# A decay-attention stage whose next head's tables are made block by block over eight steps

## Chip, cores and metric

The kernel runs on one core of a Trainium2 chip. The metric is the device time of one execution in microseconds. The engines are TensorE (PE in the profile, its weight loads PEld), VectorE (DVE), ScalarE (ACT), GpSimd (POOL) and SyncE (SP, which issues the DMAs). They run their own instruction streams and meet at semaphores.

## The reference

Eight layers run over x, 8 x 512 tokens of 128 channels, each added to x after a layer norm: causal attention with rotary positions, an expert layer, the decay attention, the expert layer again, grouped attention, another expert layer, bilinear attention and that expert layer again. Only the decay attention is touched. Cut to what matters, for each of 16 heads and each of 8 sequences:

```python
E = exp(clip(-mu * |t_i - t_j|, -30, 0))          # one table for a head
V = sigma / (2 mu) * (1 - E*E) + (eta + gamma)    # one table for a head
maha = max(qn_i + E*E * kn_j - 2 * E * s_ij, 0) / V
logits = coef * log1p(maha / nu) - 0.5 * DH * log(V)     # then causal mask
A = softmax(logits);  out = A @ v
```

E and V depend on the head and on the distance alone, so the kernel computes them once for a head and uses them for its eight sequences. So do the sines and cosines that turn queries and keys.

## The kernel before

`stage_decay` works on one item, a head and a sequence, at a time: 16 heads x 8 sequences are 128 items. T is 512, and of the 512 x 512 scores only the lower triangle is made, as four blocks of 128 queries: block 3 has 512 columns, block 2 has 384, block 1 has 256 and block 0 has 128, 1280 columns in all. `BLOCKS` is (3, 2, 1, 0), `part(tile, i)` is a block's place in a tile.

`pipeline(eng, step)` writes the same loop on each engine: two heads unrolled (16 steps) ahead, a hardware loop of six turns of which each is two heads (so five returns to its start), two heads behind, and four steps of tail. Step n is written with its item's place m in the unrolled loop, head h and sequence b (0 to 7, called the step's number below). A step works on several items at once: item n + 1 or n + 2 is projected and turned, item n is scored, items n - 1 to n - 4 go through maxima, exponentials, transposes, values and the output. The order within a step is written out by hand for each engine, and each engine runs in order, so a wait on an instruction holds everything behind it.

On VectorE a step is: the reciprocal of row sums, `rotate_queries` of n + 1 (two multiplies that read the projection's banks, L1571 and L1574, and free them for TensorE), `key_terms`, `decay`, `clamp` of n, `logits` of n - 1 (L1620, reads `l_tab`), `rotate_keys` of n + 2, `maxima` of n - 1 (L1626), then the table work of the next head if there is any.

On ScalarE a step is: `exponentials` of n - 2 (with a table load), the squares of the keys (L1729), the copy of the values, two copies of transposed probabilities, the key norms (L1744, which wait for a product of TensorE that needs the squares of the keys), the squares of the queries, a third copy, a table load and the logarithm of n (L1753), the scaling of outputs (L1775), and the query norms (L1748), the last instruction of a step.

On TensorE a step is: two query projections (L1459), the values' projection (L1453, which waits for VectorE's L1571), `values` of n - 3 (L1505), transposes, the key projection, the key norms' product (L1457), transposes, `scores` of n + 1, and the query norms (L1468).

On GpSimd a step is: the addition of the queries' halves (L1884), the addition of outputs to x (L1911), the key decays `g` (L1902, four), the addition of the keys' halves (L1892); in steps 6, 7, 0, 1 and 2 of a head it also makes two instructions each of the next heads' `angle`.

The tables of head h + 1 are made while head h runs, in these places:

- step 3, VectorE, `fold_angles`: the angle is clamped (L1640) and folded (L1641); the two shifts are copied (L1643, two columns); `z`, the scaled distances, is made (L1646) when the previous head's `e_tab` is made.
- step 4, ScalarE: `decays`, four exponentials of `z` into the blocks of `e_tab` (L1794), behind the step's exponentials; `decay_squares` (L1800) ahead of the key norms; `variances` (L1804) and `phases`, a sine and a cosine with a table load (L1785, L1786), behind the third copy.
- step 5, ScalarE: `log_variances` (L1811), behind the step's logarithm.
- step 6, VectorE: `additive`, four operations (L1652) that make the blocks of `l_tab` from the logarithm `lnv` and the mask, behind the maxima.

The tables `e_tab`, `l_tab`, `vnu`, `sin`, `cos` and `shift` have two places each, one for each parity of the head. `z`, `lnv`, `angle` and `folded` have one.

Of the kernel before, what the change touches and what calls it, by code (L numbers as in the profile page):

```python
# [29 lines left out]
def ds(start, size):  # L30
    return bass.ds(start, size)
# [1230 lines left out]
def stage_decay(core, w):  # L1262
# [27 lines left out]
             "t_full", "pt_free_0", "pt_free_1", "y_full", "recip_done", "scaled_done", "x_done",  # L1290
             "angle_made", "angle_ready", "phase_ready", "z_ready", "squares_ready", "etab_ready", "epacked_ready",
             "v_ready", "lnv_ready", "tables_ready", "var_ready", "rstd_ready", "xn_ready", "turned", "taken",
# [31 lines left out]
    with ExitStack() as ctx:  # L1324
# [44 lines left out]
        def part(tile, i):  # L1369

            return tile[:, START[i]:START[i] + WIDTH[i]]
# [190 lines left out]
        def _(dve):  # L1562
# [73 lines left out]

            def fold_angles(t, p):
                table_chain.at(t * TABLE_STEPS)
                dve.wait_ge(S["angle_made"], t + 1)
                count_table(nc.vector.tensor_scalar(angle[:, :], angle[:, :], BOUND, -BOUND, ALU.min, ALU.max))  # L1640
                nc.vector.scalar_tensor_tensor(folded[:, :], angle[:, :], -1.0, angle[:, :], ALU.mult, ALU.max).then_inc(S["angle_ready"], 1)  # L1641

                nc.vector.tensor_copy(shift[:, p, :], shifts[:, :, ds(t, 1)].rearrange("p s a -> p (s a)"))  # L1643

                wait(dve, "etab_ready", t)
                nc.vector.tensor_scalar(z[:, :], dist[:, :], neg_mu[:, ds(t, 1)], -30.0, ALU.mult, ALU.max).then_inc(S["z_ready"], 1)  # L1646

            def additive(t, p):

                dve.wait_ge(S["lnv_ready"], t + 1)  # L1650
                for i in BLOCKS:
                    last = nc.vector.scalar_tensor_tensor(part(l_tab[:, p], i), lnv[:, T - WIDTH[i]:T], lnv_coef[:, ds(t, 1)],  # L1652
                                                          mask[:, T - WIDTH[i]:T], ALU.mult, ALU.add)
                last.then_inc(S["tables_ready"], 1)

            def step(n, m, h, b):
                if exists(n - 3):
                    sums(*item_of(n, m, h, b, -3)[:2])
                if exists(n + 1):
                    rotate_queries(at(n, 0), *item_of(n, m, h, b, 1))  # L1660
                if exists(n):
                    if b == 0:
                        dve.wait_ge(S["v_ready"], h + 1)
                    key_terms(n, m)
                    decay(n, m, h, b)
                    clamp(n, m)
                if exists(n - 1):
                    logits(*item_of(n, m, h, b, -1))
                if exists(n + 2):
                    rotate_keys(at(n, 3), *item_of(n, m, h, b, 2))  # L1670
                if exists(n - 1):
                    maxima(*item_of(n, m, h, b, -1)[:2])
                if tables_wanted(h):
                    if b == 3:
                        fold_angles(h + 1, 1 - parity(m))
                    if b == 6:
                        additive(h + 1, 1 - parity(m))

# [24 lines left out]

            const(nc.vector.scalar_tensor_tensor(dist[:, :], dist[:, :], -1.0, dist[:, :], ALU.mult, ALU.max))
            fold_angles(0, 0)
            additive(0, 0)
            rotate_keys(ahead(0), 0, 0, 0, 0)
# [12 lines left out]
        def _(act):  # L1720
# [66 lines left out]

            def decays(t, p):

                act.wait_ge(S["z_ready"], t + 1)  # L1790
                wait(act, "clamp_done", (t - 1) * (B * 4))
                wait(act, "g_ready", (t - 1) * B)
                for i in BLOCKS:
                    last = nc.scalar.activation(part(e_tab[:, p], i), z[:, T - WIDTH[i]:T], ACT.Exp)  # L1794
                last.then_inc(S["etab_ready"], 1)

            def decay_squares(t, p):
                act.wait_ge(S["etab_ready"], t + 1)
                wait(act, "lnv_ready", t)
                nc.scalar.activation(vnu[:, p, :], e_tab[:, p, FULL:TOTAL], ACT.Square).then_inc(S["squares_ready"], 1)  # L1800
# [12 lines left out]
            def step(n, m, h, b):  # L1813
                wanted, p = tables_wanted(h), 1 - parity(m)
                nxt, old = item_of(n, m, h, b, 1), item_of(n, m, h, b, -2)
                if exists(n - 2):
                    exponentials(*old[:2])
                if wanted and b == 4:
                    decays(h + 1, p)
                if exists(n + 1):  # L1820
                    squares(*nxt[:2], 0)
                    take(at(n, 2), "v", *nxt)
                if exists(n - 2):
                    take_turned(*old[:2], 0)
                    take_turned(*old[:2], 1)
                if wanted and b == 4:
                    decay_squares(h + 1, p)
# [3 lines left out]
                if exists(n - 2):  # L1831
                    take_turned(*old[:2], 2)
                if wanted and b == 4:
                    variances(h + 1, p)
                    phases(h + 1, p)
                if exists(n):
                    log(n, m)
                if wanted and b == 5:
                    log_variances(h + 1, p)
# [21 lines left out]
            phases(0, 0)  # L1861
            decays(0, 0)
            decay_squares(0, 0)
# [242 lines left out]
```

## Time and profile before

| | us |
|---|---|
| median of 3 runs | 5072.96 (5064.14 to 5084.22) |
| the profiled execution | 5079.85 |
| its span | 5077.8 |

| engine | busy us over the span | share |
|---|---|---|
| TensorE, matmuls | 4330.7 | 85% |
| VectorE | 3317.8 | 65% |
| ScalarE | 2462.3 | 48% |
| GpSimd | 1531.9 | 30% |

The shares are averages over stages with different limits. The decay stage is the stretch from about 780 to 2400 us. Times in the rows below are microseconds from the start of the span. The rows of head 3 stand for the others: its steps 3 to 7 and the turn of the hardware loop behind it.

### The profile page before, as it was taken

Reading aid. Unit: us, or ns where it says so; the run is one execution under the profiler, and the core shown is the slowest. Engines: PE = TensorE matmul, PEld = TensorE weight load, DVE = VectorE, ACT = ScalarE, POOL = GpSimd, SP = SyncE. Lnnn points to the kernel's source line nnn. Section 1 sums busy time; section 2 is a strip of 40 time slices with the busy share of each in tenths; the row PEclk is TensorE's granted clock in tenths of the full one; section 3 lists DMA queues with packets and bytes.
Section 4 is the critical chain, followed back from the end, with each engine's and each line's share of the span. In section 5 each row is a group of like instructions: output and inputs, shape, how many; then the busy total and the mean of one; then the engine's idle time right before and its main releaser. Section 6 shows DMA issues by size and latency. Waiting matters only on the chain. (4 is left out here: it accounts for less than half of the span.)

```text
span 5077.8 us, 78409 instructions
## 1 busy us (share of the span) xinstructions
PE 4330.7 (85%) x25509; PEld 2604.1 (51%) x25552; DVE 3317.8 (65%) x6405; ACT 2462.3 (48%) x4446; POOL 1531.9 (30%) x1428
## 2 busy tenths in 40 slices
PE   3888767998999889988658988899996888799998
PEld 1444555666666666666533333455553222265655
DVE  4666467998889888998556666343444877644443
ACT  1433306999999988999003333222221655522221
POOL 2222005776667666765123332000001111000000
PEclk9989888999999999999769999899997999999999
DMA  2222101111111101110111111100001222110000
GB/s 58 49 42 41 45 16 36 25 23 24 23 25 26 24 22 26 25 23 18 46 43 49 51 34 40 43 5 3 4 2 32 48 41 35 21 40 5 2 4 17
DMA packets 129104, 144.38 MB, mean 28 GB/s; under 512 B 15896, under 2 KB 99036, under 8 KB 128736
## 3 DMA queue, kind: packets, MB, share of 16 engines
q1 hardware_dynamic: 128752, 139.90, 11.7%
q8 instruction: 196, 3.21, 0.3%
q14 instruction: 156, 1.28, 0.1%
HBM read 69.07 MB, written 22.54 MB: 18 GB/s over the span
## 5 line engine op out<-in xcount | busy, mean ns | idle before, releaser
L792 ACT ACTIVATE probs<-score_bank 128x1024 f32<-128x1024 f32 (+1 forms) x576 | 563.6, 978 | 822.4 <-PE score_bank L671 821.1
L926 DVE TENSOR_REDUCE maxima<-max_bank 128x2 f32<-128x1024 f32 (+2 forms) x576 | 667.5, 1161 | 410.1 <-PE max_bank L631 409.7
L1184 ACT ACTIVATE silu<-gate_bank 128x512 f32<-128x512 f32 (+1 forms) x432 | 257.2, 596 | 925.7 <-PE up_bank L1126 925.7
L126 POOL TENSOR_TENSOR rstd<-var_eps,minus_half 128x4 f32<-128x4 f32 x72 | 72.7, 1010 | 1881.5 <-DVE var_eps L121 1881.5
L1204 DVE TENSOR_TENSOR hidden<-up_bank,silu 128x512 f32<-128x512 f32 (+1 forms) x432 | 296.5, 689 | 476.2 <-ACT silu L1184 467.9
L1902 POOL TENSOR_TENSOR g<-knorm,e_tab 128x512 f32<-128x512 f32 (+3 forms) x512 | 448.0, 909 | 370.0 <-ACT knorm L1744 370.0
L1125 PE MATMUL gate_bank<-xcur,wg 128*128 128x512 f32 (+1 forms) x864 | 460.0, 615 | 47.7 <-DVE hidden L1204 43.3
L1215 DVE SCALAR_TENSOR_TENSOR x<-down_bank,gates,x 128x128 f32 (+1 forms) x1088 | 306.5, 344 | 251.4 <-PE down_bank L1111 211.9
L1126 PE MATMUL up_bank<-xcur,wu 128*128 128x512 f32 (+1 forms) x864 | 454.0, 608 | 0.0
L1111 PEld LDWEIGHTS down_bank<-wd,hidden 128*128 128x128 f32 (+1 forms) x3456 | 406.0, 191 | 64.7 <-issue 64.7
L686 PE MATMUL out_bank<-probs,v 128*32 128x256 f32 (+2 forms) x4352 | 423.8, 405 | 0.9 <-ACT probs L792 0.5
L671 PE MATMUL score_bank<-q,k 64*128 64x512 bf16 (+2 forms) x1504 | 306.6, 369 | 125.7 <-DVE maxima L926 57.8
L1459 PE MATMUL proj_bank<-xT,pack 128*128 128x512 f32 x768 | 388.3, 615 | 22.3 <-issue 12.2
L1111 PE MATMUL down_bank<-wd,hidden 128*128 128x128 f32 (+1 forms) x3456 | 406.5, 274 | 0.0
L1505 PE MATMUL y_bank<-v,pT 128*128 128x128 f32 x2560 | 333.6, 290 | 48.0 <-ACT scaled L1775 48.0
L631 PE MATMUL max_bank<-k,q 62*128 62x512 bf16 (+3 forms) x1525 | 318.3, 375 | 44.3 <-DMA q<-v_scratch 20.5
L1505 PEld LDWEIGHTS y_bank<-v,pT 128*128 128x128 f32 x2560 | 321.6, 206 | 51.1 <-issue 51.1
L1479 PE MATMUL s_bank<-k,q 128*128 128x512 f32 (+3 forms) x1024 | 299.6, 435 | 4.2 <-POOL q L1884 2.6
L1759 ACT ACTIVATE u<-u,neg_max 128x512 f32<-128x512 f32 (+3 forms) x512 | 281.4, 551 | 1.5
L1126 PEld LDWEIGHTS up_bank<-xcur,wu 128*128 128x128 f32 (+1 forms) x864 | 160.8, 186 | 225.2 <-issue 225.2
L1125 PEld LDWEIGHTS gate_bank<-xcur,wg 128*128 128x128 f32 (+1 forms) x864 | 145.6, 187 | 215.9 <-DVE hidden L1204 129.2
L671 PEld LDWEIGHTS score_bank<-q,k 64*128 64x128 bf16 (+1 forms) x1536 | 91.3, 95 | 320.9 <-issue 156.4
(203 smaller groups left out, 7885.9 us busy)
## 6 DMA issues: line engine op xcount, KB each, us to landing
swapped<-crossed SPq DMA_DIRECT2D x256, 128.0 KB, 2.3
xcur<-xT SPq DMA_DIRECT2D x56, 256.0 KB, 2.3
q<-g_scratch SPq DMA_DIRECT2D x96, 128.0 KB, 2.8
a_scratch<-parts SPq DMA_DIRECT2D x16, 384.0 KB, 2.5
k<-a_scratch SPq DMA_DIRECT2D x96, 64.0 KB
q<-a_scratch SPq DMA_DIRECT2D x96, 64.0 KB
g_scratch<-parts SPq DMA_DIRECT2D x16, 384.0 KB, 2.5
v_scratch<-parts SPq DMA_DIRECT2D x16, 384.0 KB, 4.0
```

Source lines behind the costliest of these rows:

```text
L631: last = nc.tensor.matmul(bank[:, at:at + cols], q[rows, place, c, h // cfg.lanes, j * P:(j + 1) * P], k[rows, place, c, cfg.khead(h) // c ...
L671: last = nc.tensor.matmul(bank, k[rows, place, c, cfg.khead(h) // cfg.lanes, j * P:(j + 1) * P], q[rows, place, c, h // cfg.lanes, first * ...
L686: last = nc.tensor.matmul(out_bank[ST * r:ST * (r + 1), g % OP, low:high], v[:, place, j, cfg.khead(g * HG + r), :], probs[:, where, r % 2 ...
L792: nc.scalar.activation(probs[:, (g * NS + o) % SLOTS, :, 0:width], score_bank[:, o % SP_, :, 0:width], ACT.Exp, scale=cfg.scale).then_inc( ...
L926: nc.vector.tensor_reduce(out, found, AX_X, ALU.max).then_inc(max_free, 1)
L1111: last = nc.tensor.matmul(out, hid[0:H[c], e_parity(place, e), c, j * P:(j + 1) * P], wd[0:H[c], e, c, :], start=(c == 0), stop=(c == CHUN ...
L1125: nc.tensor.matmul(gate_bank[0:H[c], bank, :], wg[:, e, cols], xcur[:, place, :], start=True, stop=True)
L1126: nc.tensor.matmul(up_bank[0:H[c], bank, :], wu[:, e, cols], xcur[:, place, :], start=True, stop=True).then_inc(up_full, 1)
L1215: last = nc.vector.scalar_tensor_tensor(tokens, down_bank[:, e_parity(place, e), j * C:(j + 1) * C], gates[:, ds(b * TB + j, 1), e:e + 1]. ...
L1459: last = nc.tensor.matmul(out, pack[:, p, PACKED.index(what), :], core.xT[:, b * T:(b + 1) * T], start=True, stop=True)
L1505: last = nc.tensor.matmul(y_bank[:, i * P:(i + 1) * P], part(pT[:, m % 2], i)[:, j * P:(j + 1) * P], v[:, m % 4, j, :], start=(j == 0), st ...
L1902: last = nc.gpsimd.tensor_tensor(part(g[:, m % 2], i), knorm[:, 0:WIDTH[i]], part(e_tab[:, parity(m)], i), ALU.mult)
```

## The change

The work on the next head's tables is moved to other steps, and block by block.

- VectorE: the copy of the shifts and `z` become `distances`, which runs in step 2. `fold_angles` keeps the clamp and the fold, in step 3. `additive` makes one block for a call: block 3 in step 6, block 2 in step 7, blocks 1 and 0 in step 0 of the new head itself, where they stand behind everything else of the step. Only block 0 counts `tables_ready`. Each call waits for the logarithm.
- ScalarE: the exponentials of blocks 3 and 2 run in step 3, those of blocks 1 and 0 in step 5. The squares move from step 4 to step 5, the variances from step 4 to step 6, the logarithm from step 5 to step 6. The phases stay in step 4. A new semaphore `etab_started` counts the first pair of exponentials; the squares wait for it. The second pair counts `etab_ready`.
- GpSimd, TensorE and SyncE: unchanged.

```diff
-            def fold_angles(t, p):
+            def fold_angles(t):
                 table_chain.at(t * TABLE_STEPS)
                 dve.wait_ge(S["angle_made"], t + 1)
                 count_table(nc.vector.tensor_scalar(angle[:, :], angle[:, :], BOUND, -BOUND, ALU.min, ALU.max))
                 nc.vector.scalar_tensor_tensor(folded[:, :], angle[:, :], -1.0, angle[:, :], ALU.mult, ALU.max).then_inc(S["angle_ready"], 1)
 
+            def distances(t, p):
                 nc.vector.tensor_copy(shift[:, p, :], shifts[:, :, ds(t, 1)].rearrange("p s a -> p (s a)"))
 
                 wait(dve, "etab_ready", t)
                 nc.vector.tensor_scalar(z[:, :], dist[:, :], neg_mu[:, ds(t, 1)], -30.0, ALU.mult, ALU.max).then_inc(S["z_ready"], 1)
 
-            def additive(t, p):
+            def additive(t, p, i):
 
                 dve.wait_ge(S["lnv_ready"], t + 1)
-                for i in BLOCKS:
-                    last = nc.vector.scalar_tensor_tensor(part(l_tab[:, p], i), lnv[:, T - WIDTH[i]:T], lnv_coef[:, ds(t, 1)],
-                                                          mask[:, T - WIDTH[i]:T], ALU.mult, ALU.add)
-                last.then_inc(S["tables_ready"], 1)
+                last = nc.vector.scalar_tensor_tensor(part(l_tab[:, p], i), lnv[:, T - WIDTH[i]:T], lnv_coef[:, ds(t, 1)],
+                                                      mask[:, T - WIDTH[i]:T], ALU.mult, ALU.add)
+                if i == 0:
+                    last.then_inc(S["tables_ready"], 1)
...
                 if tables_wanted(h):
+                    if b == 2:
+                        distances(h + 1, 1 - parity(m))
                     if b == 3:
-                        fold_angles(h + 1, 1 - parity(m))
+                        fold_angles(h + 1)
                     if b == 6:
-                        additive(h + 1, 1 - parity(m))
+                        additive(h + 1, 1 - parity(m), 3)
+                    if b == 7:
+                        additive(h + 1, 1 - parity(m), 2)
+                if b == 0 and not (isinstance(h, int) and not 0 < h < H):
+                    additive(h, parity(m), 1)
+                    additive(h, parity(m), 0)
...
-            def decays(t, p):
-
-                act.wait_ge(S["z_ready"], t + 1)
-                wait(act, "clamp_done", (t - 1) * (B * 4))
-                wait(act, "g_ready", (t - 1) * B)
-                for i in BLOCKS:
+            def decays(t, p, blocks):
+                if blocks[0] == 3:
+                    act.wait_ge(S["z_ready"], t + 1)
+                    wait(act, "clamp_done", (t - 1) * (B * 4))
+                    wait(act, "g_ready", (t - 1) * B)
+                for i in blocks:
                     last = nc.scalar.activation(part(e_tab[:, p], i), z[:, T - WIDTH[i]:T], ACT.Exp)
-                last.then_inc(S["etab_ready"], 1)
+                last.then_inc(S["etab_ready" if blocks[-1] == 0 else "etab_started"], 1)
 
             def decay_squares(t, p):
-                act.wait_ge(S["etab_ready"], t + 1)
+                act.wait_ge(S["etab_started"], t + 1)
...
-                if wanted and b == 4:
-                    decays(h + 1, p)
+                if wanted and b == 3:
+                    decays(h + 1, p, (3, 2))
+                if wanted and b == 5:
+                    decays(h + 1, p, (1, 0))
...
-                if wanted and b == 4:
+                if wanted and b == 5:
                     decay_squares(h + 1, p)
...
+                if wanted and b == 6:
+                    variances(h + 1, p)
                 if wanted and b == 4:
-                    variances(h + 1, p)
                     phases(h + 1, p)
                 if exists(n):
                     log(n, m)
-                if wanted and b == 5:
+                if wanted and b == 6:
                     log_variances(h + 1, p)
```

Ahead of the loop the tables of head 0 are made by the same calls, `distances` ahead of `fold_angles`.

## Rows read from the trace of the kernel before

**Rows 1.** by stretch: PE, PEld, DVE, ACT, POOL busy; PEclk; DMA share; GB/s

```profile
800.00:2400.00 1600.00, 1450.89 (x7845) 1025.64 (x7844) 1440.37 (x2416) 1450.81 (x3054) 1096.19 (x1037) 0.97 0.11 24
```

**Rows 2.** one line of the kernel, L1748: count, duration, first and last start

```profile
L1748 ACT ACTIVATE qnorm<-t_bank,shift x128: 246/280/283, 801.6 to 2389.3; 128x4 f32<-128x4 f32 x128
```

**Rows 3.** the table by stretch: head 3, steps 0 to 2, and step 7

```profile
1102.20:1135.80 33.60, 33.40 (x187) 23.31 (x186) 31.67 (x54) 32.13 (x70) 27.81 (x27) 1.00 0.11 25
...
1189.60:1204.80 15.20, 12.28 (x61) 9.64 (x62) 10.46 (x20) 9.85 (x22) 9.62 (x10) 0.85 0.15 36
```

**Rows 4.** timeline of ScalarE, head 3, step 4 (start, duration, instruction, idle before)

```profile
1147.90 0.28 ACT L1748 ACTIVATE qnorm<-t_bank,shift 128x4 f32<-128x4 f32 x1
...
1151.69 1.53 ACT L1794 ACTIVATE e_tab<-z 128x512 f32<-128x512 f32 x4
...
1155.83 0.69 ACT L1744 ACTIVATE knorm<-proj_bank,shift 128x512 f32<-128x512 f32 x1 [0.24 <-PE proj_bank L1457]
...
1157.30 0.82 ACT L1804 ACTIVATE vnu<-vnu,shift 128x512 f32<-128x512 f32 x1
...
1164.26 0.28 ACT L1748 ACTIVATE qnorm<-t_bank,shift 128x4 f32<-128x4 f32 x1
```

**Rows 5.** timeline of VectorE, head 3, end of step 3 to step 5

```profile
1146.31 0.49 DVE L1640 TENSOR_SCALAR angle<-angle 128x512 f32<-128x512 f32 x1
...
1147.59 1.23 DVE L1643 COPY shift<-shifts 128x2 f32 x1
...
1149.22 0.65 DVE L1571 SCALAR_TENSOR_TENSOR q_parts<-proj_bank,cos 128x512 f32<-128x512 f32 x1
...
1160.07 0.69 DVE L1571 SCALAR_TENSOR_TENSOR q_parts<-proj_bank,cos 128x512 f32<-128x512 f32 x1 [0.54 <-PE proj_bank L1459]
```

**Rows 6.** timeline of ScalarE, head 3, steps 5 to 7

```profile
1174.48 0.61 ACT L1811 ACTIVATE lnv<-vnu 128x512 f32<-128x512 f32 x1
...
1182.16 0.69 ACT L1744 ACTIVATE knorm<-proj_bank,shift 128x512 f32<-128x512 f32 x1 [0.43 <-PE proj_bank L1457]
...
1185.05 1.27 ACT L1753 ACTIVATE u<-u 128x1280 f32<-128x1280 f32 x1
...
1187.22 0.28 ACT L1748 ACTIVATE qnorm<-t_bank,shift 128x4 f32<-128x4 f32 x1
...
1202.83 0.28 ACT L1748 ACTIVATE qnorm<-t_bank,shift 128x4 f32<-128x4 f32 x1
```

**Rows 7.** timeline of VectorE: head 3, steps 3 and 6; head 4, step 6

```profile
1135.85 0.69 DVE L1571 SCALAR_TENSOR_TENSOR q_parts<-proj_bank,cos 128x512 f32<-128x512 f32 x1 [0.41 <-PE proj_bank L1459]
...
1174.65 0.69 DVE L1571 SCALAR_TENSOR_TENSOR q_parts<-proj_bank,cos 128x512 f32<-128x512 f32 x1 [2.85 <-PE proj_bank L1459]
...
1185.11 4.46 DVE L1652 SCALAR_TENSOR_TENSOR l_tab<-lnv,lnv_coef,mask 128x512 f32<-128x512 f32 x4
...
1289.21 3.61 DVE L1652 SCALAR_TENSOR_TENSOR l_tab<-lnv,lnv_coef,mask 128x512 f32<-128x512 f32 x4
```

**Rows 8.** timeline of TensorE behind its idle stretches: steps 4, 5, 7, loop's turn

```profile
1049.13 1.16 PE L1453 MATMUL proj_bank<-wvo,xT 128*128 x8 [2.72 <-DVE q_parts L1571]
...
1164.53 1.69 PE L1505 MATMUL y_bank<-v,pT 128*128 128x128 f32 x13 [2.55 <-ACT scaled L1775]
...
1190.38 1.86 PE L1453 MATMUL proj_bank<-wvo,xT 128*128 x7 [3.16 <-DVE q_parts L1571]
...
1203.15 3.21 PE L1459 MATMUL proj_bank<-xT,pack 128*128 128x512 f32 x4 [2.14 <-issue]
```

**Rows 9.** the table by stretch, behind the gap in head 2, step 4

```profile
1049.50:1053.50 4.00, 4.00 (x24) 4.00 (x23) 4.00 (x7) 2.77 (x9) 2.51 (x2) 0.58 0.02 4
```

**Rows 10.** timeline of VectorE ahead of the loop, the tables of head 0

```profile
775.05 0.16 DVE L1643 COPY shift<-shifts 128x2 f32<-128x2 f32 x1
...
785.79 1.94 DVE L1652 SCALAR_TENSOR_TENSOR l_tab<-lnv,lnv_coef,mask 128x512 f32<-128x512 f32 x4 [10.19 <-ACT lnv L1811]
```

**Rows 11.** timeline of GpSimd, head 3, end of step 3

```profile
1147.15 1.64 POOL L1892 TENSOR_TENSOR k<-straight,swapped 128x512 f32<-128x512 f32 x1
```

More of the change, by code:

```diff
@@ L1290, in stage_decay @@
              "t_full", "pt_free_0", "pt_free_1", "y_full", "recip_done", "scaled_done", "x_done",
-             "angle_made", "angle_ready", "phase_ready", "z_ready", "squares_ready", "etab_ready", "epacked_ready",
+             "angle_made", "angle_ready", "phase_ready", "z_ready", "squares_ready", "etab_started", "etab_ready", "epacked_ready",
              "v_ready", "lnv_ready", "tables_ready", "var_ready", "rstd_ready", "xn_ready", "turned", "taken",
@@ L1704, in _ @@
             const(nc.vector.scalar_tensor_tensor(dist[:, :], dist[:, :], -1.0, dist[:, :], ALU.mult, ALU.max))
-            fold_angles(0, 0)
-            additive(0, 0)
+            distances(0, 0)
+            fold_angles(0)
+            for i in BLOCKS:
+                additive(0, 0, i)
             rotate_keys(ahead(0), 0, 0, 0, 0)
@@ L1861, in _ @@
             phases(0, 0)
-            decays(0, 0)
+            decays(0, 0, (3, 2))
+            decays(0, 0, (1, 0))
             decay_squares(0, 0)
```

## Prediction

> **What bounds the kernel now.** I read the stage table first, then the decay stage's steps, then what ended each idle stretch. Only the decay stage is touched: in the 1600 us that hold nearly all of it TensorE is busy 1451, ScalarE 1451 and VectorE 1440 us, at a mean granted clock of 0.97 [rows 1]. No engine has room to speak of, so a step is a loop through three engines. The stage has 128 steps; the last instruction of each step on ScalarE runs from 801.6 to 2389.3 us, 12.50 us apart on average [rows 2]. Three steps without table work took 33.60 us, 11.2 each [rows 3]; I use 11.22. So 127 steps would take 1425 us; the stage takes 1588, and the 163 us between them belong to the fifteen heads that prepare a next one: 10.9 us a head. That is the pool this change can draw from.
>
> Call D the start of a step on VectorE (first multiply of the queries' projection), A its start on ScalarE (behind the query norms), K the start of ScalarE's key norms within it. In head 3, step 4, VectorE was late and everything hung on it: K came 6.61 after D, the next D 4.24 after K [rows 4, 5]. In step 6 the next A came 5.06 after K [rows 6]. So in a plain step A trails D by 0.82, and K trails A by 11.22 - 5.06 = 6.16. These give: K is the later of D + 6.61 and A + 6.16 + what is put ahead of K; the next A is K + 5.06 + what is put behind; the next D is the later of K + 4.24 and VectorE's own end. VectorE reaches the end of its plain work 10.46 us after D [rows 5, 7], and waited 0.41 for TensorE before a plain step [rows 7], so it has some 0.7 us to spare. If it comes later than that, TensorE stands still ahead of the values' projection and ScalarE loses the lateness less 0.37 (0.82 + 6.16 - 6.61).
>
> By this the extra of a head is: step 4, 16.36 - 11.22 = 5.14 [rows 4]; step 5, the logarithm of the variances, 0.52; step 7, the consequence of the four additive tables that VectorE makes at the end of step 6. They took 4.4 us or a little more in five of the fifteen heads and 3.6 in nine [rows 7]; with 4.46 the TensorE gap was 3.16 us [rows 8], ScalarE's step 15.61 [rows 6]. By the relations alone step 7 loses 2.8 with 4.46 and 2.0 with 3.6, 2.2 on average. Sum 7.9. The other 3.0 us a head are of two kinds: a stall on "issue" at each of the five returns to the loop's start, 2.14 us on TensorE alone [rows 8] and some 3 us with what follows, about 1.0 a head; and the clock. Four microseconds behind a 2.7 us gap had a granted clock of 0.58, mostly the 1.2 GHz level [rows 8, 9], and step 7 of head 3 had 0.85 [rows 3]. Over the stage 0.97 means about 1600 x 0.03 x 2 = 96 us at the lower level at most, 48 us or 3.2 a head lost, of which I take 2.0 to be on the path, since that is what is left over.
>
> **The change, part by part.** ScalarE's work is conserved: the same four exponentials, square, variances, sine and cosine with one load of the sine table, logarithm. Exponentials stay behind exponentials and the logarithm behind a logarithm, so no table load is added. What moves:
>
> Step 2, VectorE: the copy of the shifts and the distances, together 1.63 us where they stood [rows 5]. The copy of two columns took 0.16 before the loop [rows 10] and 1.23 in it [rows 5]. In step 2 this makes VectorE 0 to 0.9 late. Step 3 now has two of the four exponentials ahead of K on ScalarE. All four took 1.53, 1.44 from start to next start; two large ones 0.94, two small ones 0.50 by their widths. 0.94 hides a lateness up to 1.3, so step 3 costs 0.94 and the copy nothing. Without that cover it would cost up to 0.5.
>
> Step 3, VectorE: the fold alone, 1.28 [rows 5]. D of step 4 comes 11.74 after D, against K + 4.24 = about 11.65. Cost 0.1 (0 to 0.3); in the kernel before the fold, copy and distances together made VectorE 2.9 us later, hidden almost wholly under ScalarE's 1.44 of exponentials. So this part of the move saves little.
>
> Step 4, ScalarE: variances and phases together were 8.43 - 5.06 = 3.37 behind K [rows 4]; variances alone 0.82, less some 0.1 of idle that they fill, so the phases are 2.65. Step 5: two exponentials 0.50 and the square, which falls mostly into ScalarE's wait for the key norms: 0.6 together. Step 6: variances 0.71 and logarithm 0.52: 1.23. ScalarE's sum is 0.94 + 2.65 + 0.60 + 1.23 = 5.4 against 5.7 before: no gain of note.
>
> **The wait that is added** is in step 6. The logarithm (0.61, of which 0.09 overlaps) used to be one step ahead of its reader; in head 3 it ran at 1174.48 and the reader at 1185.11 [rows 6, 7]. Now both are in step 6. ScalarE's big logarithm of the step ended at 1186.32, 11.67 after D [rows 6, 7], of which 0.52 was inherited from step 5; with the variances put in, the small logarithm ends at 11.15 + 0.71 - 0.09 + 0.61 = 12.4 after D. VectorE is there at 10.46 and stands still for 1.9 us. Behind it in its queue are the reciprocal and the queries' multiplies of step 7, and TensorE's values' projection waits for these. Then one additive table: all four took 1.94 uncontended before the loop [rows 10] and up to 4.46 in it [rows 7]; the largest lies between 0.7 and 1.5. D of step 7 is 13.1 to 13.9 after D; A is 6.98 + 5.06 + 1.23 = 13.27. Step 7 costs 11.67 - (A - D) - 11.22 = 0.3 to 1.1, I take 0.7. It was 2.2. Step 7's own table (0.5 to 1.2) makes the first step of the next head lose 0 to 0.45, I take 0.2. The last two tables there (0.65 by their share of 1.94, 2.4 if each meets GpSimd) make step 1 lose 0 to 1.65; I take 0.6, since the values' mean in the loop is about twice the uncontended one. The three added waits on a logarithm long done and the counting of blocks are nothing that shows: 0 to 0.1 a head.
>
> Sum: 0.94 + 0.1 + 2.65 + 0.6 + 1.23 + 0.7 + 0.2 + 0.6 = 7.0 against 7.9. The clock: now there are gaps of TensorE of 2.0 to 3.2 us ahead of step 4 and step 7 and of 2.55 within step 5 [rows 8], the last ending with ScalarE. The first shrinks under 1 us, the one of step 5 by the variances' 0.7 to 1.9, the one of step 7 to some 2.3; new ones of about 1 us come in front of steps 0 and 1. Half the falls should go: 1.0 of 2.0. The returns of the loop are left alone, 1.0. Gain 0.9 + 1.0 = 1.9 a head, 28 us for fifteen. The profiled run took 5079.85 us (span 5077.8), so it would be 5052; that run lies 6.9 us above the median of three, and the forecast for the median is 5073 - 28 = 5045.
>
> **A rule that speaks against it.** Every table operation of VectorE in the loop met one of GpSimd: the copy that takes 0.16 alone ran 1.23 beside the keys' addition, itself 1.64 [rows 5, 10, 11]. The Trainium skill, page "SBUF — State Buffer", section "SBUF: two separate sides", says that the port pair shared by VectorE and GpSimd is an exclusive lock, taken by whichever starts first for its whole instruction. The trace agrees. By that rule four pieces in four places can each wait out a GpSimd instruction, where back to back they share waits; the rival worked out from rows is the second below.
>
> **Rivals.** (1) Hidden anyway: ScalarE's work is conserved, VectorE's lateness at step 4 was hidden before, and the new wait takes the upper end (1.1) with the clock falling as often. For it: the three engines' equal busy time. Then 0.5 a head remains: 8 us, 5065.
> (2) Slower: each VectorE piece waits out a GpSimd instruction, the last two in the next head's first step above all. With every upper end: 0.94 + 0.3 + 2.65 + 0.7 + 1.23 + 1.1 + 0.45 + 1.65 = 9.0, clock 2.4, returns 1.0: 12.4 against 10.9, 22 us slower, 5095. It decides once the two tables of step 0 take more than some 2.4 us and the fold and step 7's piece reach their ends too. Against it: GpSimd has some 30% of its time free [rows 1].
> (3) The blocks fall into GpSimd's free time and TensorE has hardly a gap: 0.94 + 2.65 + 0.6 + 1.23 + 0.3 = 5.7, clock 0.5, returns 1.0: 7.2, gain 3.7, 55 us, 5018. Against it: the wait for the logarithm, which I cannot argue away.
> That the change does not do what it says: the squares need only the block that the first pair of exponentials writes, and no reader of a table comes earlier than its writer, so I give it nothing of its own.
>
> **Chances.** Forecast 0.45 (its own range 5033 to 5056), rival 1 0.27, rival 3 0.18, rival 2 0.10. The range that holds 8 in 10 goes from 5016 to 5076: it takes in most of rival 3 and rival 1 and leaves out most of rival 2. Half a per cent, about what can be told from no change, is 25 us. Seven tenths of the forecast and all of rival 3: faster 0.50; the rest of the forecast, rival 1 and a fifth of rival 2: same 0.42; slower 0.08.
>
> **What would show it.** ScalarE's step 4 falls from 16.4 to about 14, steps 3, 5 and 6 rise to 12.2, 11.8 and 12.5, step 7 falls from 13.3 to 15.6 down to about 12, steps 0 and 1 of the next head rise by under 1. VectorE waits 1 to 2 us in front of the additive table at the end of step 6 and nowhere else. The copy is shorter than 1.2 if it lies in a free place. Fewer stretches at the lower clock; the stage 28 us shorter and everything outside it as before. I am wrong if the step after the logarithm still loses over 2 us, if ScalarE loses in steps 0 to 2, or if the clock falls as often as before.

## The result and the profile after

| | before | changed | ratio |
|---|---|---|---|
| median of 6 runs, us | 5079.72 | 5038.69 | 0.9919 (0.9898 to 0.9941) |
| the profiled execution's span, us | 5077.8 | 5042.5 | |

The change gains 41 us, 0.8%, which is beyond the half per cent that the prediction drew as its line; 28 had been forecast. The same kernel before now has a median 7 us above the one shown ahead of the prediction, so gains, not times, are compared below.

The stage's own gain, from the line of the query norms, the last instruction of each ScalarE step (columns as in [rows 2]), and from the table by stretch (columns as in [rows 1]), both of the changed kernel:

```profile
L1758 ACT ACTIVATE qnorm<-t_bank,shift x128: 246/279/283, 800.2 to 2347.1; 128x4 f32<-128x4 f32 x128
```

```profile
800.00:2350.00 1550.00, 1433.82 (x7825) 1005.15 (x7825) 1406.94 (x2403) 1438.56 (x3040) 1092.25 (x1036) 0.99 0.11 25
```

128 steps now take 1546.9 us, 12.18 each, in place of 1587.7 and 12.50 [rows 2]. The 40.8 us between them are the whole gain: in this pair of executions the span fell by 35.3 us, so the rest, whose work is the same, took 5.5 us longer, which is less than the 16 us between the fastest and the slowest of the six runs of the changed kernel. TensorE's mean granted clock rose from 0.97 [rows 1] to 0.99.

The starts of that instruction, subtracted one from the next, give each step's length on ScalarE. The means over heads 1 to 14, in us, with what the prediction's terms make of each (11.22 plus the term; the 0.1 of the fold is put in step 3):

| step | 0 | 1 | 2 | 3 | 4 | 5 | 6 | 7 | sum |
|---|---|---|---|---|---|---|---|---|---|
| before | 12.35 | 11.22 | 11.22 | 11.21 | 16.99 | 12.17 | 11.21 | 14.26 | 100.63 |
| changed | 12.26 | 11.21 | 11.21 | 12.14 | 13.92 | 11.75 | 12.44 | 12.81 | 97.74 |
| predicted, clock falls and returns of the loop left out | 11.42 | 11.82 | 11.22 | 12.26 | 13.87 | 11.82 | 12.45 | 11.92 | 96.8 |

Head 3 in the changed kernel, timeline of ScalarE, against [rows 4, 6]:

```profile
1127.85 0.28 ACT L1758 ACTIVATE qnorm<-t_bank,shift 128x4 f32<-128x4 f32 x1
...
1131.64 1.03 ACT L1804 ACTIVATE e_tab<-z 128x512 f32<-128x512 f32 x2
...
1140.00 0.28 ACT L1758 ACTIVATE qnorm<-t_bank,shift 128x4 f32<-128x4 f32 x1
...
1153.87 0.28 ACT L1758 ACTIVATE qnorm<-t_bank,shift 128x4 f32<-128x4 f32 x1
...
1165.59 0.28 ACT L1758 ACTIVATE qnorm<-t_bank,shift 128x4 f32<-128x4 f32 x1
...
1176.52 0.61 ACT L1821 ACTIVATE lnv<-vnu 128x512 f32<-128x512 f32 x1
...
1178.04 0.28 ACT L1758 ACTIVATE qnorm<-t_bank,shift 128x4 f32<-128x4 f32 x1
...
1189.79 0.28 ACT L1758 ACTIVATE qnorm<-t_bank,shift 128x4 f32<-128x4 f32 x1
```

Steps 3 to 7 are 12.15, 13.87, 11.72, 12.45 and 11.75 long. The same stretch on VectorE, against [rows 5, 7]:

```profile
1126.49 0.15 DVE L1644 COPY shift<-shifts 128x2 f32 x1
...
1164.77 0.69 DVE L1571 SCALAR_TENSOR_TENSOR q_parts<-proj_bank,cos 128x512 f32<-128x512 f32 x1 [3.36 <-PE proj_bank L1459]
...
1177.26 0.75 DVE L1652 SCALAR_TENSOR_TENSOR l_tab<-lnv,lnv_coef,mask 128x512 f32<-128x512 f32 x1 [1.96 <-ACT lnv L1821]
1178.02 0.66 DVE L1571 SCALAR_TENSOR_TENSOR q_parts<-proj_bank,cos 128x512 f32<-128x512 f32 x1
```

The predicted wait is there: 1.96 us for the logarithm, which ends 12.36 after D of step 6 (12.4 forecast). D of step 7 comes 13.25 after D of step 6, inside 13.1 to 13.9; in the even heads from 2 to 12 it is 14.11 to 14.14, just outside. The copy of the shifts is at 0.15 us, no longer 1.23.

Head 2, step 6, is not the same. Timelines of VectorE and of GpSimd at its end, then TensorE's first instruction behind its gap:

```profile
1079.16 1.61 DVE L1652 SCALAR_TENSOR_TENSOR l_tab<-lnv,lnv_coef,mask 128x512 f32<-128x512 f32 x1 [1.96 <-ACT lnv L1821]
1080.78 0.65 DVE L1571 SCALAR_TENSOR_TENSOR q_parts<-proj_bank,cos 128x512 f32<-128x512 f32 x1
```

```profile
1079.19 1.04 POOL L1941 TENSOR_TENSOR angle<-steps,omega 128x512 f32<-128x512 f32 x1
1080.30 1.37 POOL L1943 TENSOR_TENSOR turns<-angle,turn_consts 128x512 f32<-128x512 f32 x1
```

```profile
1081.60 1.15 PE L1453 MATMUL proj_bank<-wvo,xT 128*128 x8 [2.89 <-DVE q_parts L1571]
```

In head 3 GpSimd's angle instruction, 0.07 us behind the table's start, was the one that took longer:

```profile
1177.33 1.59 POOL L1941 TENSOR_TENSOR angle<-steps,omega 128x512 f32<-128x512 f32 x1
```

The two start together, and who waits for whom changes from head to head: in the six even heads 2 to 12 GpSimd starts 0.02 to 0.04 us behind the profile's start of the table and keeps its 1.04, and the table takes 1.61; in the odd heads from 3 on it starts 0.06 to 0.08 behind, takes 1.59, and the table takes 0.75. The start that the profile prints for a VectorE instruction that has to wait is therefore not the moment at which its work begins. 0.86 us more lateness makes TensorE's gap 2.9 instead of 2.0, and behind 2.9 the clock fell in all six heads, behind 2.0 in none of this run. The stretch behind the gap in head 2 and the one in head 3 (columns as in [rows 1]):

```profile
1082.00:1086.00 4.00, 4.00 (x26) 4.00 (x25) 4.00 (x7) 2.34 (x9) 2.51 (x2) 0.63 0.00 0
1180.00:1184.00 4.00, 4.00 (x30) 3.39 (x30) 4.00 (x8) 3.76 (x12) 2.55 (x3) 1.00 0.02 4
```

So step 7 takes 11.76 us in odd heads and 14.26 in even ones: about 0.8 of the 2.5 for the lateness and 1.7 for the time at the lower level (1.2 GHz). Over the stage the trace's record of the granted clock has 22 stretches at the lower level before and 12 after. Of the 12, seven are in step 7 (heads 0 to 12, the even ones), three right behind a return of the loop, in step 0 of heads 6, 8 and 12, and two in step 5, of heads 9 and 13.

### The profile page after: what moved, and what is told of

Read it like the earlier page. It is cut to its first block and busy times, and to the rows that moved or that the text cites. A ratio compares the mean times of both kernels' runs of the same rounds, so it can differ in the third digit from the quotient of the medians.

```text
span 5042.5 us, 78457 instructions
## 1 busy us (share of the span) xinstructions
PE 4338.6 (86%) x25552; PEld 2591.0 (51%) x25552; DVE 3294.1 (65%) x6405; ACT 2456.9 (49%) x4446; POOL 1529.2 (30%) x1428
## 5 line engine op out<-in xcount | busy, mean ns | idle before, releaser
L671 PE MATMUL score_bank<-q,k 64*128 64x512 bf16 (+4 forms) x1536 | 316.7, 374 | 117.9 <-DVE maxima L926 55.5
L1459 PE MATMUL proj_bank<-xT,pack 128*128 128x512 f32 x768 | 387.2, 613 | 20.9 <-issue 10.9
L631 PE MATMUL max_bank<-k,q 62*128 62x512 bf16 (+5 forms) x1536 | 323.2, 380 | 46.3 <-DMA q<-v_scratch 23.4
L1505 PE MATMUL y_bank<-v,pT 128*128 128x128 f32 x2560 | 323.4, 284 | 37.3 <-ACT scaled L1785 37.3
L1505 PEld LDWEIGHTS y_bank<-v,pT 128*128 128x128 f32 x2560 | 311.8, 200 | 40.4 <-issue 40.4
```

The costliest lines, as they stand in the source:

```text
L631: last = nc.tensor.matmul(bank[:, at:at + cols], q[rows, place, c, h // cfg.lanes, j * P:(j + 1) * P], k[rows, place, c, cfg.khead(h) // c ...
L671: last = nc.tensor.matmul(bank, k[rows, place, c, cfg.khead(h) // cfg.lanes, j * P:(j + 1) * P], q[rows, place, c, h // cfg.lanes, first * ...
L1459: last = nc.tensor.matmul(out, pack[:, p, PACKED.index(what), :], core.xT[:, b * T:(b + 1) * T], start=True, stop=True)
L1505: last = nc.tensor.matmul(y_bank[:, i * P:(i + 1) * P], part(pT[:, m % 2], i)[:, j * P:(j + 1) * P], v[:, m % 4, j, :], start=(j == 0), st ...
```

## The experiments

Stage is the time from the first to the last of those query norms in the profiled run; falls are the stretches at the lower level of the clock that start in it. The ratio is to the kernel before, timed on the same chip; stage and step 7 come from one profiled execution each. The five returns of the loop make up 11.4 to 17.7 us of a stage: one cost 1.8 to 2.6 us where the clock did not fall behind it, and mostly 3.0 to 3.9 where it did. So a few us of difference between two stages can be theirs.

| run | ratio to before | stage, us | falls | step 7, mean us |
|---|---|---|---|---|
| the kernel before | 1 | 1587.7 | 22 | 14.26 |
| the change | 0.9919 (0.9898 to 0.9941) | 1546.9 | 12 | 12.81 |
| split only | 0.9916 (0.9897 to 0.9936) | 1545.5 | 14 | 11.21 |
| no split | 1.0048 (1.0031 to 1.0065) | 1608.5 | 29 | 16.43 |
| ScalarE's moves only | 0.9957 (0.9941 to 0.9974) | 1566.8 | 16 | 14.28 |
| logarithm in step 5 | 0.9882 (0.9865 to 0.9898) | 1525.9 | 7 | 11.21 |
| block 3 in step 7 | 0.9870 (0.9854 to 0.9887) | 1529.3 | 12 | 11.21 |
| angles in step 5 | 0.9916 (0.9900 to 0.9933) | 1540.9 | 14 | 12.24 |
| logarithm and angles in step 5 | 0.9875 (0.9850 to 0.9899) | 1522.7 | 4 | 11.22 |
| two reductions added | 0.9879 (0.9863 to 0.9896) | 1529.7 | 5 | 11.22 |
| four reductions added | 0.9908 (0.9892 to 0.9925) | 1543.3 | 8 | 11.21 |
| pieces in the gap | 0.9832 (0.9815 to 0.9848) | 1500.6 | 7 | 11.21 |

**Split only.** The kernel before with `additive` as in the changed kernel and nothing else.

```diff
                     if b == 6:
-                        additive(h + 1, 1 - parity(m))
+                        additive(h + 1, 1 - parity(m), 3)
+                    if b == 7:
+                        additive(h + 1, 1 - parity(m), 2)
+                if b == 0 and not (isinstance(h, int) and not 0 < h < H):
+                    additive(h, parity(m), 1)
+                    additive(h, parity(m), 0)
```

> The kernel before with one part of the change: the additive tables alone are spread over steps 6, 7, 0; everything else stands where it stood. Theory L (VectorE's lateness ahead of step 7 is what the change takes away, with the clock falls it causes): step 7 of ScalarE falls from a mean of 14.3 to 11.2-11.8 us, step 4 stays at 16.4 to 17; 3 us a head, 40 us faster than before, as fast as the whole change or faster, because nothing waits for the logarithm. Theory S (the spread of ScalarE's table work is what gains): under 10 us faster than before.

42 us faster: this one part gains as much as the whole change. Step 7 fell by 3.05 us a head, steps 4 and 5 (17.38 and 11.94 on average, 29.3 together) kept the 29.2 that they had. Theory L holds, S falls.

**No split.** The changed kernel with the four tables back to back in step 6.

```diff
                     if b == 6:
-                        additive(h + 1, 1 - parity(m), 3)
-                    if b == 7:
-                        additive(h + 1, 1 - parity(m), 2)
-                if b == 0 and not (isinstance(h, int) and not 0 < h < H):
-                    additive(h, parity(m), 1)
-                    additive(h, parity(m), 0)
+                        for i in BLOCKS:
+                            additive(h + 1, 1 - parity(m), i)
```

> The whole change, but the four additive tables are again made back to back in step 6, now behind the logarithm of the same step. Theory L: VectorE waits 1.9 us for the logarithm and then works 3.6 to 4.5 us, so it is 4 to 5 us late for step 7, which takes 15 to 16.5 us in every head; stage 10 us longer than before, 50 us longer than the changed kernel. Theory S: most of the gain stays, within 15 us of the changed kernel.

22 us slower than before by the medians, 62 slower in the stage than the change; the expectation's direction holds, the 10 us was too little. Step 7 takes 15.9 to 16.1 us in the odd heads, as expected, and 17.0 to 17.4 in the even heads 2 to 12, more than expected. Its timelines of VectorE and TensorE, head 3:

```profile
1175.92 0.69 DVE L1571 SCALAR_TENSOR_TENSOR q_parts<-proj_bank,cos 128x512 f32<-128x512 f32 x1 [2.06 <-PE proj_bank L1459]
...
1188.44 3.50 DVE L1652 SCALAR_TENSOR_TENSOR l_tab<-lnv,lnv_coef,mask 128x512 f32<-128x512 f32 x4 [1.98 <-ACT lnv L1817]
1191.95 0.66 DVE L1571 SCALAR_TENSOR_TENSOR q_parts<-proj_bank,cos 128x512 f32<-128x512 f32 x1
```

```profile
1192.75 2.07 PE L1453 MATMUL proj_bank<-wvo,xT 128*128 x8 [4.78 <-DVE q_parts L1571]
```

The same wait, then 3.5 us of tables: a gap of 4.78. The eight matmuls behind it take 2.07 where they took 1.15: the clock is already down when they start, by its record 0.2 us earlier. There is a fall at every gap of this size (4.7 to 4.9 us in heads 1 to 13).

**ScalarE's moves only.** No split, and variances and logarithm in step 5, so that nothing waits for them.

```diff
                     if b == 6:
-                        additive(h + 1, 1 - parity(m), 3)
-                    if b == 7:
-                        additive(h + 1, 1 - parity(m), 2)
-                if b == 0 and not (isinstance(h, int) and not 0 < h < H):
-                    additive(h, parity(m), 1)
-                    additive(h, parity(m), 0)
+                        for i in BLOCKS:
+                            additive(h + 1, 1 - parity(m), i)
...
-                if wanted and b == 6:
+                if wanted and b == 5:
                     variances(h + 1, p)
...
-                if wanted and b == 6:
+                if wanted and b == 5:
                     log_variances(h + 1, p)
```

> Everything of the change but the spread of the additive tables, with variances and logarithm in step 5, so that the four tables in step 6 wait for nothing. This is what ScalarE's moves are worth by themselves. Theory L: step 3 takes 12.15, step 4 13.87 in place of 16.4 to 18, step 5 12.95, and step 7 loses 1.6 in place of 2.2 (ScalarE is itself 1.2 late in step 6) plus clock falls; 15 to 30 us faster than before, of which nearly all is clock falls that no longer follow step 4. If ScalarE's moves are worth nothing without the split: within 10 us of before.

21 us faster, as expected. Steps 3, 4 and 5 sum to 39.1 against 40.4 before. ScalarE's work is the same; before, 1.05 us a head of these steps were clock falls (steps 4 and 5 sum to 29.16, of which 22.44 + 5.14 + 0.52 = 28.1 are the relations'), and no fall stands at step 4 any more. Step 7 stays at 14.28 (14.26 before): less lateness is charged, but the clock falls there in ten of the heads 1 to 14, against six before.

**Logarithm in step 5.** The changed kernel with both steps of the logarithm's making one step ahead of their reader (the last two hunks above, alone).

> The whole change, but the variances and the logarithm run in step 5, one step ahead of their reader. Theory L: VectorE waits for nothing in step 6, step 6 falls from 12.45 to 11.22 and step 5 rises from 11.72 to about 12.95, step 7 falls from 11.76 and 14.26 to about 11.2; no clock falls there; 2.1 us a head, 28 us faster than the changed kernel (about 5010). If the lock at the port with GpSimd is what counts, rather than the wait, step 7 still has 12 to 14 us in every second head.

60 us faster than before by the ratio (63 by the medians), and 21 less in the stage than the change, where 28 were expected. Steps 5, 6, 7 take 12.97, 11.21, 11.21 as expected. The table of step 6 in head 3, its timeline on VectorE:

```profile
1156.25 0.69 DVE L1571 SCALAR_TENSOR_TENSOR q_parts<-proj_bank,cos 128x512 f32<-128x512 f32 x1 [3.36 <-PE proj_bank L1459]
...
1166.70 1.30 DVE L1652 SCALAR_TENSOR_TENSOR l_tab<-lnv,lnv_coef,mask 128x512 f32<-128x512 f32 x1
...
1168.71 0.69 DVE L1571 SCALAR_TENSOR_TENSOR q_parts<-proj_bank,cos 128x512 f32<-128x512 f32 x1 [0.62 <-PE proj_bank L1459]
```

The table starts 10.45 after D, still meets GpSimd (1.30), and VectorE then waits for TensorE: it is early. So the change's wait for the logarithm costs what this run gains, 1.4 us a head: 1.6 in step 7, less 0.2 by which step 0 is longer here.

**Block 3 in step 7.** The other way to take the wait away, with ScalarE left alone.

```diff
-                    if b == 6:
-                        additive(h + 1, 1 - parity(m), 3)
                     if b == 7:
+                        additive(h + 1, 1 - parity(m), 3)
                         additive(h + 1, 1 - parity(m), 2)
```

> The whole change, with the additive table of block 3 moved from step 6 to step 7, where it stands with block 2; the logarithm stays in step 6. Theory L: no wait in step 6 and no lateness ahead of step 7, which takes 11.2; two tables of 1.35 to 2.7 us at the end of step 7 make VectorE 0.6 to 2 late for step 0, which loses 0.2 to 1.6; 0 to 20 us faster than the changed kernel. If waits for the logarithm cost nothing and it is only the tables' own time, the lateness moves one step on and the time stays.

17.6 us less in the stage than the change, inside the 0 to 20 expected. Step 7 is plain, step 0 too except at the returns of the loop, and step 1 loses 0.1, although two tables of 1.25 and 1.08 us stand in step 7. Where no return of the loop lies between, VectorE's D of step 0 comes 12.77 us after that of step 7, 1.55 later than plain. But ScalarE is itself 1.23 late from its work in step 6, so that by the relations TensorE could not have had D before 12.45; the 0.32 us left are below the 0.37 that cost nothing.

**Angles in step 5.**

```diff
-                if b >= 6 and tables_wanted(h + 1):
-                    angles(h + 2, 2 * b - 12, 2 * b - 10)
+                if b in (5, 7) and tables_wanted(h + 1):
+                    angles(h + 2, b - 5, b - 3)
```

> The whole change, with GpSimd's first two angle instructions in step 5 in place of step 6, so that none stands beside the additive table of step 6. In the changed kernel GpSimd's angle instruction starts 0.02 to 0.04 us behind the table's start in even heads, and the table takes 1.61 us; 0.06 to 0.08 behind it in odd heads, and it takes 0.75. Theory P (who is first at the port decides the even heads): the table takes 0.75 in every head, TensorE's gap ahead of step 7 is 2.0, step 7 takes 11.8 in even heads too (14.26 in the changed kernel); 15 to 17 us faster than the changed kernel. Rival: the even heads' 14.26 has to do with the place in the unrolled loop; then nothing changes.

The table takes 0.75 in every head from 2 to 13, the gap is 2.02 to 2.04 in all of them: the port decides the 0.86 us of the even heads. But only 6 us were gained in the stage, not 15, and none that the timing of the whole can tell. In heads 4, 6, 10 and 12 the clock fell behind the 2.04 all the same, and step 7 took 13.4; in heads 2 and 8 it did not, and step 7 took 11.78. In the six odd heads it never fell. So the port is not all that sets the even heads apart: the rival, the place in the unrolled loop, keeps a part in where the clock falls. Heads 4 and 8, behind the same gap, the timeline of TensorE and the table by stretch:

```profile
1277.74 0.93 PE L1453 MATMUL proj_bank<-wvo,xT 128*128 x6 [2.04 <-DVE q_parts L1571]
...
1669.69 1.15 PE L1453 MATMUL proj_bank<-wvo,xT 128*128 x8 [2.04 <-DVE q_parts L1571]
```

```profile
1279.00:1283.00 4.00, 4.00 (x24) 4.00 (x23) 4.00 (x8) 2.50 (x10) 1.77 (x2) 0.58 0.00 0
1672.00:1676.00 4.00, 4.00 (x25) 2.91 (x24) 4.00 (x7) 3.03 (x9) 0.72 (x1) 1.00 0.00 0
```

**Logarithm and angles in step 5.** Both edits.

> Logarithm in step 5 and GpSimd's first two angle instructions in step 5 too. The additive table of step 6 falls from 1.29 us on average to about 0.75, but VectorE was not late for step 7 in the run with the logarithm in step 5, so nothing is gained: within 5 us of that run. If the port's waits cost time wherever they fall, 8 us faster.

3 us less in the stage than with the logarithm alone, of which 2 are the returns of the loop. That is within what was expected, though not for the reason given: the table still takes 1.30, since without the wait it starts 2 us earlier, beside the key decays and not beside the angles. It costs nothing where VectorE is early.

**Two and four reductions added**, to the kernel with the logarithm in step 5. Their results are read by nobody. The edit with four, beside the logarithm's; with two it is `range(2)`:

```diff
+                if b == 1 and tables_wanted(h):
+                    for j in range(4):
+                        nc.vector.tensor_reduce(spare[:, j:j + 1], mask[:, :], AX_X, ALU.max)
```

> The kernel with the logarithm in step 5, plus work that nobody reads: two reductions of 512 columns at the end of VectorE's step 1 in each of the fifteen heads that prepare tables. They use no port with GpSimd, so this prices lateness by itself. Two add 1.2 us: VectorE is 0.5 late for step 2, which should lose 0.1 to 0.2 us (lateness less 0.37), 2 us in all. If every microsecond of VectorE counts, it is 18 us.

> As the run with two reductions, with four: 2.4 us, VectorE 1.7 late for step 2, which loses 1.3 to 1.4 us without a clock fall, and some 1.6 more where the gap of TensorE is followed by one. 20 us by the relations alone, 30 to 40 us if the clock falls in half of the heads or more.

Two: 3.8 us more in the stage than without them; step 2 loses 0.3 at the median and 0.4 on average, more than the 0.1 to 0.2 expected. Four: 17.4 us more; step 2 takes 12.7 at the median, a loss of 1.48 where 1.3 to 1.4 were expected. Its losses in heads 1 to 14 add up to 23 us; the returns of the loop took 5 us less in this run. Head 3 with four, timelines of VectorE and TensorE:

```profile
1113.50 2.45 DVE L1686 TENSOR_REDUCE spare<-mask 128x1 f32<-128x512 f32 x4
1115.95 0.65 DVE L1572 SCALAR_TENSOR_TENSOR q_parts<-proj_bank,cos 128x512 f32<-128x512 f32 x1
```

```profile
1116.66 1.16 PE L1454 MATMUL proj_bank<-wvo,xT 128*128 x8 [1.81 <-DVE q_parts L1572]
```

The first 1.2 us of VectorE's added work cost a quarter to a third of themselves, the next 1.2 all of it: lateness, not work, is what is paid. Of the gaps ahead of step 2 in heads 1 to 14, twelve are 1.5 to 1.9 us long and have no fall behind them; of the two near 2.2, in heads 1 and 14, the second has.

**Pieces in the gap.** The kernel with the logarithm in step 5, with ScalarE's pieces ahead of the key norms, one a step, and `distances` in step 1. Not shown in the lines: the old call of `variances` in step 5 goes, and block 3 alone counts `etab_started`.

```diff
-                if wanted and b == 3:
-                    decays(h + 1, p, (3, 2))
-                if wanted and b == 5:
-                    decays(h + 1, p, (1, 0))
...
                     take_turned(*old[:2], 1)
-                if wanted and b == 5:
-                    decay_squares(h + 1, p)
+                if wanted and b == 2:
+                    decays(h + 1, p, (3,))
+                if wanted and b == 3:
+                    decay_squares(h + 1, p)
+                if wanted and b == 4:
+                    decays(h + 1, p, (2,))
+                if wanted and b == 5:
+                    variances(h + 1, p)
+                if wanted and b == 6:
+                    decays(h + 1, p, (1, 0))
                 if exists(n + 1):
                     take(at(n, 4), "knorm", *nxt)
```

> The kernel with the logarithm in step 5, and ScalarE's table pieces put one by one into its 0.43 us idle time ahead of the key norms: exponentials of block 3 in step 2, squares in step 3, block 2 in step 4, variances in step 5, blocks 1 and 0 in step 6; VectorE's distances one step earlier. By the relations each piece costs its length less 0.43: steps 2 to 6 lose 0.1, 0.4 (the fold, no longer covered), 2.65, 0.8, 0.1 and step 7 0 to 0.5 (the table of block 3, no longer covered) in place of 0.94, 2.65, 1.75 in steps 3 to 5. 10 to 20 us faster than with the logarithm in step 5. Rival: the idle time is no slack, since TensorE would start later; then nothing is gained.

88 us, 1.7%, faster than before, and 25 less in the stage than with the logarithm in step 5: above what was expected. The timeline of ScalarE, head 3, steps 1 to 3:

```profile
1105.88 0.69 ACT L1754 ACTIVATE knorm<-proj_bank,shift 128x512 f32<-128x512 f32 x1 [0.43 <-PE proj_bank L1457]
...
1116.56 0.64 ACT L1804 ACTIVATE e_tab<-z 128x512 f32<-128x512 f32 x1
1117.10 0.69 ACT L1754 ACTIVATE knorm<-proj_bank,shift 128x512 f32<-128x512 f32 x1
...
1127.78 0.64 ACT L1811 ACTIVATE vnu<-e_tab 128x512 f32<-128x512 f32 x1
1128.32 0.69 ACT L1754 ACTIVATE knorm<-proj_bank,shift 128x512 f32<-128x512 f32 x1
```

The 0.43 us wait ahead of the key norms is filled, and the next key norms still come 11.22 later: a 512-column exponential in step 2 and the squares in step 3 for nothing. Steps 2, 3, 6 and 7 are plain (medians 11.22); step 4 keeps the sine's table and 14.1, step 5 takes 11.9. This version beats both kernels.

## Why the prediction was right, and what it mis-sized

**Right.** The direction and the range: the gain of 41 us lies between the forecast's 28 and the 55 of the third rival. The three relations between D, A and K carried the steps: 12.15, 13.87, 11.72 and 12.45 measured in steps 3 to 6 of head 3, against 12.26, 13.87, 11.82 and 12.45. "No gain of note" for ScalarE's own work holds, and the pool of 10.9 us a head was 10.8 (100.63 less eight times 11.22). Step 3: the copy and distances cost nothing under the two exponentials, as argued. Step 7: the wait, its length and VectorE's place behind it came as worked out; without the clock the relations give 0.5 in odd heads and 1.3 in even ones, 0.9 on average against 0.7 taken. With the clock the step loses 3.0 in the even heads: there the prediction's own sign of being wrong, more than 2 us in the step after the logarithm, came true, and on average over the heads (1.6) it did not.

**Mis-sized: the term of steps 0 and 1.** "I take 0.2" and "0.6" a head for the tables of step 7 and of the new head's first step; measured 0 (step 1 takes 11.21; step 0's 12.26 is the returns of the loop, as before). The three tables took 0.93, 0.54 and 0.54 us on average: away from the others they met GpSimd far less than the four in a row had, which ran at twice their uncontended 1.94. What they leave in lateness is below the 0.37 us that TensorE and ScalarE give back, but for step 7 of the even heads 2 to 12: its table takes 1.39 us, and costs nothing because TensorE is still behind from the clock's fall and VectorE waits 0.75 us for it. 0.8 x 15 = 12 us of the 13 that the forecast was short; the smaller errors, 0.1 each in steps 3 and 5, 0.2 the other way in step 7 and some 0.2 of the clock and the returns, come to about 0.2 a head together. The fold's 0.1 was charged although the prediction's own relation gives up to 0.37 for nothing; step 4 took the 13.87 of the phases alone.

**The clock** was about right for a partly wrong reason. Half the falls were to go; 22 became 12. What remained of their cost was put at 1.0 us a head. The falls in step 7 of six of the heads 1 to 14 cost 1.7 each, 0.7 a head; the two in step 5 cost 0.2 each; the three behind returns of the loop are counted with these, which took 3.0 to 3.8 us with a fall and 1.8 and 2.3 without. Not foreseen was that in step 7 only even heads would have them.

**The rule on the port** bore out as a mechanism, but not as a cost. VectorE and GpSimd do wait for nearly all of each other's instruction: 0.75 or 1.61 for the same table, 1.04 or 1.59 for the same angles. The second rival, that four pieces in four places each wait out a GpSimd instruction, failed: the two pieces in step 0 hardly did, those of steps 6 and 7 did in the even heads only, and the one of step 7 at no cost. The place in step 6 costs 6 us in the stage (8 by step 7 alone) by the run with the angles in step 5, less than the 15 expected, because the clock fell behind the shorter gap too.

**The first rival** (hidden anyway) is answered by the two halves: the split alone is worth 42 us, ScalarE's moves alone 21, both without the wait for the logarithm 60, and with it 41. The change gives back a third of what its parts earn, in the wait that it adds.

**The third rival** was right on half of its ground: the tables in steps 7 and 0 cost nothing, as it says. It was wrong on the other: the gap ahead of step 7 stayed at 2.0 to 2.9 us, with the falls behind it, because of the wait for the logarithm. With that wait gone, 60 us were gained, a little more than its 55.

**Open.** Why the clock falls behind one 2.04 us gap and not behind another of the same length: in the run with the angles in step 5 it fell behind four of the twelve of step 7 in heads 2 to 13, all of which were 2.02 to 2.04 long. All gaps of 2.9 us ahead of step 7 in the changed kernel, and all near 4.8 in the run without the split, have a fall with them. But length alone does not order them: with ScalarE's moves only, nine of twelve gaps of 2.16 to 2.18 us were followed by one, and in the kernel before one of 3.06, ahead of step 7 of head 1, was not. Its timeline of TensorE and the table by stretch behind it:

```profile
990.46 1.16 PE L1453 MATMUL proj_bank<-wvo,xT 128*128 128x128 f32 x8 [3.06 <-DVE q_parts L1571]
```

```profile
991.00:995.00 4.00, 4.00 (x35) 3.76 (x34) 4.00 (x7) 1.86 (x6) 2.51 (x2) 1.00 0.00 0
```

No run varied the gap finely or its place against the rest of the work. Also not tried: moving the returns of the hardware loop, which cost 2.3 to 3.5 us each on average over the five, by version, the clock's falls behind them included.

## What to carry to other kernels

In a loop through several engines, write down for one plain step which instruction releases which and by how much each engine is early; then an edit's price is lateness less slack, and a sum of busy time says nothing. Work of one engine that is done once in eight steps costs least in pieces shorter than that slack, and a reader should stand a step behind its writer: splitting the tables was worth 42 us, and putting the logarithm into its reader's step took 19 of 60 away. Where an engine waits for another within each step, as ScalarE for the key norms, that hole is free room for small pieces: filling it was worth another 25 us.

## What the runs showed of the hardware that was not expected

- An instruction of VectorE and one of GpSimd whose starts lie 0.02 to 0.08 us apart in the profile can go either way, and the loser's printed duration holds the wait: 1.61 instead of 0.75, or 1.59 instead of 1.04. In the changed kernel the outcome settled into a pattern by the parity of the head; in the run without the split head 5 broke it (its first table waited too).
- The clock of TensorE can multiply lateness: step 7 took 2.5 us longer in the even heads of the changed kernel, behind 0.86 us more of it, and 1.7 of them are the lower level. With the 0.86 taken away, four of these six heads still had the fall.
- A copy of two columns costs 0.15 us in step 2 of the changed kernel, in all fifteen heads, and 1.22 to 1.23 in step 3 of the kernel before, where GpSimd's addition of the keys' halves is under way.
